# A two-layer convolution kernel: image loads issued by ScalarE, a shifted copy made by a transfer, inverses placed elsewhere

## Chip, core and metric

The kernel runs on one core of a Trainium2 chip. The metric is the device time of one execution in microseconds (us); the median of three runs is 3536.44 us (3534.05 to 3537.01).

## The reference

x is 16 images of 32 channels, 256 x 256, float32. Two residual layers, each on a group norm of x (16 groups of two channels):

```python
x = x + _L0(gn(x), ...)   # layer 0
x = x + _L1(gn(x), ...)   # layer 1

# layer 0: differences along h and w (last row, column zero), a 1x1 convolution of [x, dh, dw], and a
# spectral convolution that keeps 2 x 32 x 32 modes
feats = concatenate([x, dh, dw], axis=1)
diff_out = einsum('bchw,oc->bohw', feats, conv_w) + conv_b
xf = rfft2(x)
out_ft[:, :, :32, :32]  = einsum('bixy,ioxy->boxy', xf[:, :, :32, :32],  w1r + 1j * w1i)
out_ft[:, :, -32:, :32] = einsum('bixy,ioxy->boxy', xf[:, :, -32:, :32], w2r + 1j * w2i)
return diff_out + irfft2(out_ft)

# layer 1: a 3x3 convolution with padding 1, 32 -> 32 channels, and a bias
return conv_general_dilated(v, weight, (1, 1), ((1, 1), (1, 1))) + bias
```

## The kernel before

Three stages follow one another. `spectra` computes the statistics of the input and its low Fourier modes, `mixing` multiplies the modes with the spectral weights and puts them into DRAM, and `images` (L668 on) computes both layers, image by image. Only `images` is changed.

An image lies in SBUF with row r of each group of four image rows on partitions 32r to 32r + 31 (a partition is a channel there). It is cut into NC = 16 chunks of 16 image rows (128 partitions x 1024 values). Chunks 0 to 3 lie in `xe`, of which there are two, chunks 4 to 15 in `x1`, of which there is one. So the next image's chunk 4 cannot be loaded before this image's chunk 4 is final and stored. A load or store moves two chunks as four transfers of 256 KB (`start_load` L721, `store` L832; m = 0 to 7 counts the pairs).

A chunk passes in layer a through these steps:
- ScalarE, `produce` (L894): normalises into `hn` (L908 and, for one more column, L910; in layer 1 L914) and casts into `win` as float16 (L917). `win` is a ring of four chunks, so chunk k waits for the convolution of chunk k - 4.
- GpSimd, `low` (L869): the low part, `hn` minus the high part, into `win` (L873).
- VectorE, `skew` (L996 to 1001, `skews` L792): copies of `win` into `mid`, moved by one row for the upper 64 partitions and unmoved for the lower 64.
- TensorE, `layer0` (L1109) or `layer1` (L1142), each call half a chunk, p = 2k and 2k + 1. The half chunk with odd p reads copies of chunk k + 1 (`chunk_ready` L1100): in layer 0 ahead of the last six products, in layer 1 ahead of the first.
- VectorE, `evacuate` (L981): scales the result in PSUM and adds it to x in place (L985); after layer 0 `row_statistics` (L989, L992).

PSUM has three units of two banks; unit n waits until unit n - 3 is evacuated (`freed`). A unit is a chunk of either layer or one of the four inverses of an image (`invert` L1162: TensorE products in float32 from `gm`, then ScalarE L919 and VectorE L966 write `gi`, which layer 0 reads at L1121). The inverses of image b + 2 are made during layer 1 of image b, after chunks 2, 5, 8 and 11 (`INV` L68). `load_modes` (L726) fetches `gm` from DRAM, `constant_mode` (L977) corrects one value of it.

After layer 0 of an image come its statistics (`statistics` L1003): means over partitions by two tiny TensorE products (`mean` L1177, the first and the second each with a result of VectorE as input), a root on ScalarE (L942), some small VectorE operations, and then layer 1 can start. TensorE has half chunks 0 to 5 of the next image's layer 0 meanwhile, with the means after p = 1 and p = 2.

All programs are in order. Each engine has a body per image (`body`), two of which make one turn of a hardware loop (`turns` L805). On ScalarE the next image's chunks 0 to 3 follow this image's layer 0, and its chunks 4, 5 and 6 stand between chunks 12, 13 and 14 of layer 1 (L948). SyncE issues all transfers: the load of m = 7, the modes, `below0` (L847, one row group from the end of the ring), then stores of m = 0 to 7 with loads between them: b + 2's m = 0 and 1 after stores 1 and 2, b + 1's m = 2 to 6 after stores 3 to 7.

Of the kernel before, what the change touches and what calls it, by code (L numbers as in the profile page):

```python
# [58 lines left out]
GC = 4  # L59
# [7 lines left out]
EC = 4  # L67
INV = (2, 5, 8, 11)  # L68
# [599 lines left out]
def images(nc, x, cw, cb, w3, b3, t_inv_h, t_inv_w, mats, gmax, stat_d, modes_d, out):  # L668
    with ExitStack() as ctx:
# [38 lines left out]
        x_in = [sem(f"x1_in{i}") for i in range(2)]  # L708
        xe_in = [sem(f"xe_in{i}") for i in range(2)]
# [11 lines left out]
        def start_load(sp, b, par, m):  # L721
            for r in range(J):
                sp.dma_start(place(par, 2 * m, 2, slice(32 * r, 32 * r + 32)), rows(x, b, m)[r]
                             ).then_inc(xe_in[m] if m < 2 else x_in[m % 2], 16)
# [16 lines left out]
        lo_out = sem("win_lo")  # L741
        below0 = sem("below0")
# [7 lines left out]
        o_st = [sem(f"o_st{i}") for i in range(2)]  # L750
# [7 lines left out]
        stepped = sem("stepped")  # L758
        block = ctx.enter_context(nc.Block())
# [22 lines left out]
        def made(a, b, k):  # L782

            if a == 1:
                c = 16 + k if is_(b, B - 1) else 20 + k + max(0, k - 12)
            elif k >= EC + RING - 1 or is_(b, 0):
                c = k
            else:
                c = k - 16 if k < EC else 2 * k - 7
            return 32 * b + c, c % 2  # L790

        def skews(a, k):  # L792

            slot = k % RING
            g0 = GC * slot
            i = 1 if a == k == 0 else 0
            r = [(mid[a][0:64, :, g0 + i:g0 + GC, :], win[a][0:64, :, g0 + i:g0 + GC, :])]
            if slot < RING - 1:
                r.append((mid[a][64:128, :, g0 + 1:g0 + GC + 1, :], win[a][64:128, :, g0:g0 + GC, :]))
            else:  # L800
                r.append((mid[a][64:128, :, g0 + 1:GR, :], win[a][64:128, :, g0:GR - 1, :]))
                r.append((mid[a][64:128, :, 0:1, :], win[a][64:128, :, GR - 1:GR, :]))
            return r
# [11 lines left out]
        def _(sp):  # L815
# [4 lines left out]
            def load(b, par, m):  # L820

                if m < 2:
                    wait(sp, xe_in[m], 64 * b)
                    step_over()
                    wait(sp, o_st[m], 64 * (4 * (b - 2) + 1))
                else:
                    wait(sp, x_in[m % 2], 64 * (3 * b + (m - 2) // 2))
                    step_over()
                    wait(sp, o_st[m % 2], 64 * (4 * (b - 1) + m // 2 + 1))
                start_load(sp, b, par, m)  # L830

            def store(b, par, m):  # L832
                sp.wait_ge(freed, unit(1, b, 2 * m + 1)[0] + 1)
                step_over()
                for r in range(J):
                    sp.dma_start(rows(out, b, m)[r], place(par, 2 * m, 2, slice(32 * r, 32 * r + 32))
                                 ).then_inc(o_st[m % 2], 16)

            def body(b, par, more, inverts):

                load(b, par, NC // 2 - 1)
# [3 lines left out]
                sp.wait_ge(skewed[0], NC * b + NC)  # L845

                sp.dma_start(mid[0][0:32, :, 0:1, :], win[0][96:128, :, GR - 1:GR, :]).then_inc(below0, 16)  # L847
                for m in range(NC // 2):
                    store(b, par, m)
                    if inverts and m in (1, 2):  # L850
                        load(b + 2, par, m - 1)
                    if more and m > 2:
                        load(b + 1, 1 - par, m - 1)

            load(0, 0, 2)
            load(0, 0, 3)
            sp.wait_ge(inv_ps, IP)
            load_modes(sp, 1)
            for m in range(4, 7):
                load(0, 0, m)  # L860
            for m in range(2):
                load(1, 1, m)
            turns(sp, body)
            for i in range(2):
                sp.wait_ge(o_st[i], 64 * 4 * B)

        @block.gpsimd
        def _(pool):
# [8 lines left out]
            def body(b, par, more, inverts):  # L877
# [5 lines left out]
                for k in range(NC):  # L883
                    low(1, b, k)
                    if more and 12 <= k < 15:
                        low(0, b + 1, k - 8)
# [6 lines left out]
        def _(act):  # L893
            def produce(a, b, k, par):  # L894
# [7 lines left out]
                if a == 0:  # L902
                    if k < EC:
                        act.wait_ge(xe_in[k // 2], 64 * (b + 1))
                    else:
                        act.wait_ge(x_in[k // 2 % 2], 64 * (3 * b + (k // 2 - 2) // 2 + 1))
# [27 lines left out]
            def body(b, par, more, inverts):  # L934
                for k in range(EC + RING - 1, NC):
                    produce(0, b, k, par)
                if more:
# [18 lines left out]
            for i in range(IP):  # L956
                invert(1, i, 1)
            for k in range(EC, EC + RING - 1):
# [6 lines left out]
        def _(dve):  # L965
# [72 lines left out]
            def body(b, par, more, inverts):  # L1038
                for k in range(EC - 1, NC):
# [6 lines left out]
                    if inverts and k == 2 * EC:  # L1046
# [44 lines left out]
        def _(pe):  # L1091
# [275 lines left out]
```

## Time and profile before

| | us |
|---|---|
| median of three runs (lowest, highest) | 3536.44 (3534.05, 3537.01) |
| the profiled execution: its time | 3537.35 |
| its span, first to last instruction | 3535.5 |

| stretch of the span, us | TensorE busy | VectorE | ScalarE | GpSimd | granted clock | share of DMA engines |
|---|---|---|---|---|---|---|
| 0 to 980, spectra and mixing | 577.89 | 778.82 | 767.22 | 522.35 | 0.70 | 0.63 |
| 980 to 1080, set-up and start of `images` | 38.80 | 66.76 | 34.47 | 42.78 | 0.69 | 0.79 |
| 1080 to 3155 | 1876.63 | 1759.81 | 1141.68 | 922.36 | 0.96 | 0.49 |
| 3155 to 3536 | 331.03 | 292.36 | 189.39 | 164.47 | 0.93 | 0.47 |

Means and medians of single operations, from the profile's page: L873 on GpSimd 2154 ns; ScalarE's L908 1243 ns, L914 1242 ns and L917 1049 ns, and L910 379 ns; VectorE's L985 1283 ns and each of the two L992 of a chunk 0.68 us. From issue to landing: loads into `x1` 5.2 us, modes 6.4 us.

In a timeline row stand the start, the duration, the engine, the line, the operation and its tiles, how many instructions are merged (x), and in brackets the idle time of the engine before it with what ended it. A busy TensorE can be one at the lower clock: PEclk tells the granted clock as a share of full speed.

### The profile page before, as it was taken

How to read it: one execution, taken by the hardware profiler on the slowest of the kernel's cores; microseconds unless marked ns; L12 is line 12 of the kernel's file. 1: busy time of each engine (PE TensorE's matmuls, PEld its weight loads, DVE VectorE, ACT ScalarE, POOL GpSimd, SP SyncE). 2: the span in 40 equal slices, each digit the busy share in tenths (PEclk: the TensorE clock that was granted, in tenths of full speed). 3: DMA queues.
4: the chain of work that ended last, by engine and by line, in shares of the span. 5: the costliest groups of instructions: out<-in, count | busy, mean ns of one | idle time of the engine just before them, and what ended most of it. 6: DMA issues, size and time to landing. Idle time of an engine off the chain costs nothing.

```text
span 3535.5 us, 100423 instructions
## 1 busy us (share of the span) xinstructions
PE 2824.3 (80%) x40520; PEld 1775.0 (50%) x40520; DVE 2897.7 (82%) x5744; ACT 2132.8 (60%) x2593; POOL 1652.0 (47%) x648
## 2 busy tenths in 40 slices
PE   3767767743338999898898999889889989899897
PEld 3766666642213545545454554545455454545545
DVE  7999999945459788988889798887979888888875
ACT  5888888858726555555455555545555554555544
POOL 4777777730044444444444444434444443444533
PEclk9777677775569999999999999999999999999998
DMA  6666666636571728355372826436282644628154
GB/s 197 203 201 203 197 199 200 208 62 129 119 128 29 161 51 186 71 129 119 81 168 44 187 66 134 112 89 151 61 187 52 148 109 92 137 63 192 42 128 97
DMA packets 491724, 453.34 MB, mean 128 GB/s; under 512 B 45141, under 2 KB 488917, under 8 KB 491222
## 3 DMA queue, kind: packets, MB, share of 16 engines
q1 hardware_dynamic: 491222, 446.36, 52.8%
q8 instruction: 349, 5.72, 0.7%
q14 instruction: 153, 1.25, 0.1%
HBM read 294.73 MB, written 142.61 MB: 124 GB/s over the span
## 4 chain that ended last, share of the span: by engine, by line
issue 30%; POOL 23%; PE 8%; DVE 7%; ACT 1%; DMA 1%; SPq 0%; POOLq 0%; ACTq 0%; DVEq 0%
POOL im_win L873 23%; PE ps L1156 5%; DVE im_mid L1000 3%; DVE im_x L985 1%; DVE im_bs L992 1%; PE ps L1137 1%; PE ps L1129 1%; PE ps L1121 1%; DMA im_x<-in_x_dram 1%; PE ps L1172 0%; DVE im_gi L971 0%; ACT im_win L917 0%; DVE im_xe L985 0%; POOLq L872 0%; ACT im_hn L914 0%
## 5 line engine op out<-in xcount | busy, mean ns | idle before, releaser
L873 POOL TENSOR_TENSOR im_win<-im_hn,im_win 128x1024 f16<-128x1024 f32 (+1 forms) x512 | 1101.6, 2154 | 1405.5 <-ACT im_win L917 1396.9
L1156 PE MATMUL ps<-im_mid,im_lw 128*32 128x512 f16 x9792 | 1092.6, 382 | 175.1 <-DVE im_mid L1000 140.3
L1000 DVE COPY im_mid<-im_win 64x2080 f16<-64x2080 f16 (+2 forms) x1152 | 935.9, 822 | 195.9 <-POOL im_win L873 187.8
L1156 PE MATMUL ps<-im_win,im_lw 128*32 128x512 f16 x9216 | 1085.3, 396 | 0.0
L1156 PEld LDWEIGHTS ps<-im_mid,im_lw 128*32 128x32 f16 x9792 | 667.5, 99 | 585.6 <-DVE im_mid L1000 170.4
L258 POOL TENSOR_TENSOR sp_lo<-sp_xt,sp_hi 128x2048 f16<-128x2048 f32 x128 | 522.1, 4079 | 225.6 <-DVE sp_hi L411 187.6
L917 ACT CAST im_win<-im_hn 128x1024 f16<-128x1024 f32 (+1 forms) x512 | 536.9, 1049 | 16.2
L908 ACT ACTIVATE im_hn<-im_x,im_scc 128x1024 f32<-128x1024 f32 x192 | 238.7, 1243 | 500.3 <-PE ps L1137 360.1
L985 DVE SCALAR_TENSOR_TENSOR im_x<-ps,im_q,im_x 128x1024 f32<-128x1024 f32 x384 | 492.7, 1283 | 54.7 <-PE ps L1156 43.5
L1156 PEld LDWEIGHTS ps<-im_win,im_lw 128*32 128x32 f16 x9216 | 467.2, 100 | 3.3
L1137 PE MATMUL ps<-im_win,im_lw 128*64 128x512 f16 x1536 | 436.8, 393 | 9.1 <-DVE im_mid L1000 9.1
L1137 PE MATMUL ps<-im_mid,im_lw 128*64 128x512 f16 (+1 forms) x1728 | 439.1, 368 | 2.3 <-issue 2.3
L1129 PE MATMUL ps<-im_win,im_lwr 128*128 128x512 f16 x1536 | 430.1, 390 | 0.2 <-POOL im_win L873 0.2
L914 ACT ACTIVATE im_hn<-im_x,im_sc 128x1024 f32<-128x1024 f32 x192 | 238.5, 1242 | 197.8 <-PE ps L1156 195.6
L339 DVE BATCH_NORM_STATS2 sp_st<-sp_xt 128x6 f32<-128x512 f32 x512 | 335.6, 678 | 9.3 <-DMA sp_xt<-in_x_dram 9.3
L1121 PE MATMUL ps<-im_iw,im_gi 128*128 128x256 f16 x2048 | 321.3, 281 | 25.5 <-issue 19.4
L474 PE MATMUL ps_y<-sp_th,sp_hi 128*128 128x66 f16 x4096 | 300.5, 220 | 21.5 <-issue 12.6
L474 PEld LDWEIGHTS ps_y<-sp_th,sp_hi 128*128 128x128 f16 x4096 | 302.1, 123 | 22.9 <-issue 13.3
L277 ACT ACTIVATE sp_xt<-sp_xt,sp_sn 128x1024 f32<-128x1024 f32 x256 | 305.1, 1254 | 0.0
L474 PE MATMUL ps_y<-sp_th,sp_lo 128*128 128x66 f16 x2048 | 293.1, 221 | 0.1
L1121 PEld LDWEIGHTS ps<-im_iw,im_gi 128*128 128x128 f16 x2048 | 165.1, 101 | 228.8 <-issue 158.4
L1137 PEld LDWEIGHTS ps<-im_win,im_lw 128*64 128x64 f16 x1536 | 127.8, 109 | 283.4 <-issue 217.1
(128 smaller groups left out, 3663.5 us busy)
## 6 DMA issues: line engine op xcount, KB each, us to landing
sp_xt<-in_x_dram SPq DMA_DIRECT2D x128, 1024.0 KB, 5.9
im_x<-in_x_dram SPq DMA_DIRECT2D x384, 256.0 KB, 5.2
out_dram<-im_x SPq DMA_DIRECT2D x384, 256.0 KB, 4.5
im_xe<-in_x_dram SPq DMA_DIRECT2D x128, 256.0 KB, 5.3
out_dram<-im_xe SPq DMA_DIRECT2D x128, 256.0 KB, 3.9
modes<-sp_xi SPq DMA_DIRECT2D x256, 32.0 KB, 4.2
modes_scratch<-mx_g SPq DMA_DIRECT2D x16, 512.0 KB, 8.4
im_gm<-modes_scratch SPq DMA_DIRECT2D x32, 256.0 KB, 6.4
```

Source lines behind the costliest of these rows:

```text
L258: nc.gpsimd.tensor_tensor(lo[q % 2][:], xt[q][:], hi[q % NHI][:], ALU.subtract).then_inc(lo_out, 1)
L277: last = nc.scalar.activation(v, v, ACT.Identity, bias=sn[:, 1, q, g:g + 1], scale=sn[:, 0, q, g:g + 1])
L339: ins = nc.vector.bn_stats(st[:, c, :], xt[q][:, c].rearrange("p a w -> p (a w)"))
L474: last = nc.tensor.matmul(o, part[:, c, hh, wh * P:(wh + 1) * P], th[:, hl, hh, :], start=(k == 0), stop=(k == 5))
L873: nc.gpsimd.tensor_tensor(win[a][:, 1, g0:g0 + GC, X0:X0 + W + 1 - a], hn[h][:, :, 0:W + 1 - a], win[a][:, 0, g0:g0 + GC, X0:X0 + W + 1 - ...
L917: nc.scalar.copy(win[a][:, 0, g0:g0 + GC, X0:X0 + wd], hn[h][:, :, 0:wd]).then_inc(hi_out, 1)
L985: nc.vector.scalar_tensor_tensor(out=at, in0=ps[:, bank:bank + 2, :].rearrange("p a w -> p (a w)"), scalar=q[:, a:a + 1], in1=at, op0=ALU. ...
L1000: last = nc.vector.tensor_copy(to, of)
L1121: nc.tensor.matmul(ps[:, bank, W * i:W * (i + 1)], gi[par][:, r:r + J, :].rearrange("p h o -> p (h o)"), iw[:, hl, :], start=(i == hl == 0 ...
L1129: nc.tensor.matmul(ps[:, bank, W * at:W * (at + count)], lwr[:, wl].rearrange("p m o -> p (m o)"), rhs, start=False, stop=False, skip_grou ...
L1137: last = nc.tensor.matmul(ps[64 * half:64 * half + 64, bank, W * at:W * (at + count)], lw0[:, wl, half].rearrange("p m o -> p (m o)"), rhs ...
L1156: last = nc.tensor.matmul(ps[32 * j:32 * j + 32, bank, W * at:W * (at + count)], lw1[:, wl, j, dx, :], rhs, start=(dx == wl == xl == at == 0),
```

## The change

ScalarE issues all loads of images, SyncE keeps the stores and the modes. Each of the eight pairs gets its own semaphore for loads and for stores. In layer 0 VectorE no longer copies the lower 64 partitions of `mid`; a transfer on SyncE's queue (`shift`) moves partitions 0 to 31, the only ones of them that layer 0's weights use, and TensorE waits for it too. The next image's chunks 4 to 6 come after all of layer 1's chunks on ScalarE and GpSimd. Two of the four inverses go between layer 0 and layer 1 on TensorE, the others after chunks 4 and 9. The modes' load is the first of SyncE's work in layer 0, `constant_mode` comes at chunk 14 instead of 8. Both means come after p = 1.

```diff
-INV = (2, 5, 8, 11)
+INV = (-1, -1, 4, 9)
+INV_HI = (1, 2, 7, 12)
...
-        x_in = [sem(f"x1_in{i}") for i in range(2)]
-        xe_in = [sem(f"xe_in{i}") for i in range(2)]
+        x_in = [sem(f"x1_in{i}") for i in range(NC // 2)]
...
+        mid_in = [sem(f"mid_in{i}") for i in range(RING)]
...
-        o_st = [sem(f"o_st{i}") for i in range(2)]
+        o_st = [sem(f"o_st{i}") for i in range(NC // 2)]
...
             g0 = GC * slot
-            i = 1 if a == k == 0 else 0
-            r = [(mid[a][0:64, :, g0 + i:g0 + GC, :], win[a][0:64, :, g0 + i:g0 + GC, :])]
+            r = [(mid[a][0:64, :, g0:g0 + GC, :], win[a][0:64, :, g0:g0 + GC, :])] if a else []
...
+            def shift(b, k):
+
+                wait(sp, conv[0], 2 * NC * b + 2 * (k - RING + 1))
+                step_over()
+                sp.wait_ge(lo_out, made(0, b, k)[0] + 1)
+                g0 = GC * (k % RING)
+                sp.dma_start(mid[0][0:32, :, g0 + (k == 0):g0 + GC, :], win[0][0:32, :, g0 + (k == 0):g0 + GC, :]
+                             ).then_inc(mid_in[k % RING], 16)
...
             def body(b, par, more, inverts):
 
-                load(b, par, NC // 2 - 1)
                 if inverts:
                     sp.wait_ge(inv_ps, IP * (b + 2))
                     load_modes(sp, b + 2)
-                sp.wait_ge(skewed[0], NC * b + NC)
+                for k in range(7, NC):
+                    shift(b, k)
+                sp.wait_ge(conv[0], 2 * NC * b + 2 * (NC - RING) + 1)
 
                 sp.dma_start(mid[0][0:32, :, 0:1, :], win[0][96:128, :, GR - 1:GR, :]).then_inc(below0, 16)
+                if more:
+                    for k in range(EC):
+                        shift(b + 1, k)
                 for m in range(NC // 2):
                     store(b, par, m)
-                    if inverts and m in (1, 2):
-                        load(b + 2, par, m - 1)
-                    if more and m > 2:
-                        load(b + 1, 1 - par, m - 1)
-
-            load(0, 0, 2)
-            load(0, 0, 3)
+                    if more and m == NC // 2 - 2:
+                        shift(b + 1, 4)
+                if more:
+                    for k in (5, 6):
+                        shift(b + 1, k)
+
+            shift(0, 0)
+            shift(0, 1)
             sp.wait_ge(inv_ps, IP)
             load_modes(sp, 1)
-            for m in range(4, 7):
-                load(0, 0, m)
-            for m in range(2):
-                load(1, 1, m)
+            for k in range(2, 7):
+                shift(0, k)
...
                 for k in range(NC):
                     low(1, b, k)
-                    if more and 12 <= k < 15:
-                        low(0, b + 1, k - 8)
+                if more:
+                    for k in range(EC, EC + RING - 1):
+                        low(0, b + 1, k)
...
         def _(act):
+            def load(b, par, m):
+
+                wait(act, x_in[m], 64 * b)
+                step_over()
+                wait(act, o_st[m], 64 * (b - 1 if m < 2 else b))
+                start_load(act, b, par, m)
+
...
             def body(b, par, more, inverts):
                 for k in range(EC + RING - 1, NC):
                     produce(0, b, k, par)
+                    if k in (7, 9):
+                        load(b, par, 6 + (k == 9))
+                    if more and k in (12, 14):
+                        load(b + 1, 1 - par, (k - 12) // 2)
...
                 for k in range(NC):
                     produce(1, b, k, par)
-                    if inverts and k - 3 in INV:
-                        invert(b + 2, INV.index(k - 3), par)
-                    if more and 12 <= k < 15:
-                        produce(0, b + 1, k - 8, 1 - par)
-
+                    if more and k in (11, 12, 14, 15):
+                        load(b + 1, 1 - par, 2 + (11, 12, 14, 15).index(k))
+                    if inverts and k in INV_HI:
+                        invert(b + 2, INV_HI.index(k), par)
+                if more:
+                    for k in range(EC, EC + RING - 1):
+                        produce(0, b + 1, k, 1 - par)
+
+            for m in range(2, 4):
+                load(0, 0, m)
             scales(0, 0)
...
             for i in range(IP):
                 invert(1, i, 1)
+            for m in range(4, 6):
+                load(0, 0, m)
             for k in range(EC, EC + RING - 1):
                 produce(0, 0, k, 0)
...
-                    if inverts and k == 2 * EC:
+                    if inverts and k == NC - 2:
                         constant_mode(b + 2)
...
                         evacuate(0, b + 1, k + 1, 1 - par)
                     skew(1, b, k)
+                    if inverts and k:
+                        invert(b + 2, k - 1, par)
...
                 if k < NC:
                     pe.wait_ge(skewed[a], NC * b + k + 1)
+                if a == 0 and k < NC:
+                    pe.wait_ge(mid_in[k % RING], 16 * (NC // RING * b + k // RING + 1))
...
                     layer0(b + 1, p, 1 - par)
-                    if p in (1, 2):
-                        mean(b, p - 1)
+                    if p == 1:
+                        mean(b, 0)
+                        mean(b, 1)
...
+                if inverts:
+                    invert(b + 2, 0)
+                    invert(b + 2, 1)
                 for p in range(2 * NC):
                     layer1(b, p)
```

## Rows read from the trace of the kernel before

**Rows 1.** The root of the statistics (L942): count, durations, first and last start.
```profile
L942 ACT ACTIVATE im_sd<-ps_s,im_eps x16: 261/261/262, 1139.4 to 3451.9; 128x1 f32<-128x1 f32 x16
```

**Rows 2.** Timeline of TensorE: the starts of two half chunks of layer 0; an inverse and what follows.
```profile
2009.03 0.61 PE L1121 MATMUL ps<-im_iw,im_gi 128*128 128x256 f16 x4
...
2030.67 0.61 PE L1121 MATMUL ps<-im_iw,im_gi 128*128 128x256 f16 x4
...
2091.22 1.94 PE L1172 MATMUL ps<-im_ih,im_gm 128*32 128x256 f32 x32
2092.95 0.38 PE L1156 MATMUL ps<-im_mid,im_lw 128*32 128x512 f16 x1
```

**Rows 3.** Timeline of ScalarE, from layer 0 to the late load in layer 1.
```profile
2028.90 1.24 ACT L908 ACTIVATE im_hn<-im_x,im_scc 128x1024 f32<-128x1024 f32 x1 [1.41 <-PE ps L1137]
...
2068.74 1.24 ACT L914 ACTIVATE im_hn<-im_xe,im_sc 128x1024 f32<-128x1024 f32 x1 [1.46 <-DVE im_sc L1036]
...
2083.64 1.24 ACT L914 ACTIVATE im_hn<-im_x,im_sc 128x1024 f32<-128x1024 f32 x1 [5.42 <-PE ps L1156]
...
2087.55 1.24 ACT L914 ACTIVATE im_hn<-im_x,im_sc 128x1024 f32<-128x1024 f32 x1 [1.59 <-PE ps L1156]
...
2093.20 2.03 ACT L924 CAST im_gi<-ps 64x1024 f16<-64x1024 f32 x2 [3.33 <-PE ps L1172]
...
2130.54 1.24 ACT L908 ACTIVATE im_hn<-im_x,im_scc 128x1024 f32<-128x1024 f32 x1 [5.59 <-DMA im_x<-in_x_dram]
```

**Rows 4.** Timeline of TensorE: its gaps in one image, what follows each.
```profile
2003.47 0.61 PE L1121 MATMUL ps<-im_iw,im_gi 128*128 128x256 f16 x4 [3.71 <-issue]
...
2062.81 0.58 PE L1179 MATMUL ps_s<-im_mc,mats 128*128 128x1 f32 x2 [2.56 <-DVE im_mc L1011]
...
2066.60 0.38 PE L1179 MATMUL ps_s<-im_vv,mats 128*128 128x1 f32 x2
...
2076.47 0.61 PE L1156 MATMUL ps<-im_mid,im_lw 128*32 128x512 f16 x1 [3.68 <-DVE im_mid L1000]
...
2081.45 0.39 PE L1156 MATMUL ps<-im_mid,im_lw 128*32 128x512 f16 x1 [1.18 <-DVE im_mid L1000]
...
2140.86 0.39 PE L1156 MATMUL ps<-im_mid,im_lw 128*32 128x512 f16 x1 [4.75 <-DVE im_mid L1000]
...
2156.84 0.61 PE L1121 MATMUL ps<-im_iw,im_gi 128*128 128x256 f16 x4
```

**Rows 5.** Busy windows, just behind a gap; columns: PE, PEld, DVE, ACT, POOL, PEclk, DMA.
```profile
2076.50:2080.00 3.50, 3.50 (x36) 1.24 (x36) 3.49 (x3) 1.69 (x2) 3.50 (x2) 0.52 0.00 0
```

**Rows 6.** Timeline of VectorE: a chunk, the last evacuation, copies beside GpSimd, an inverse.
```profile
2023.24 1.28 DVE L985 SCALAR_TENSOR_TENSOR im_x<-ps,im_q,im_x 128x1024 f32<-128x1024 f32 x1
...
2025.77 1.39 DVE L1000 COPY im_mid<-im_win 64x2080 f16<-64x2080 f16 x2
...
2058.84 1.28 DVE L985 SCALAR_TENSOR_TENSOR im_x<-ps,im_q,im_x 128x1024 f32<-128x1024 f32 x1
...
2062.60 0.16 DVE L1011 TENSOR_TENSOR im_mc<-im_mv,im_b3p 128x1 f32<-128x1 f32 x1
...
2073.24 3.18 DVE L1000 COPY im_mid<-im_win 64x2080 f16<-64x2080 f16 x2 [2.98 <-POOL im_win L873]
...
2109.60 2.46 DVE L971 TENSOR_TENSOR im_gi<-ps,im_gi 64x1024 f16<-64x1024 f32 x2
```

**Rows 7.** Timeline of SyncE's queue: two loads of four transfers, the `below0` transfer.
```profile
1998.42 4.27 SPq L723 DMA_DIRECT2D im_x<-in_x_dram  x4
...
2051.09 0.68 SPq L847 DMA_DIRECT2D im_mid<-im_win  x1
...
2121.82 3.10 SPq L723 DMA_DIRECT2D im_x<-in_x_dram  x4
```

**Rows 8.** Transfers by line, issue to landing: `below0` (L847), then stores (L836).
```profile
DMA to landing us min/median/max: 1.9/1.9/2.0
...
DMA to landing us min/median/max: 2.7/4.4/7.0
```

More of the change, by code:

```diff
@@ L723, in start_load @@
                 sp.dma_start(place(par, 2 * m, 2, slice(32 * r, 32 * r + 32)), rows(x, b, m)[r]
-                             ).then_inc(xe_in[m] if m < 2 else x_in[m % 2], 16)
+                             ).then_inc(x_in[m], 16)
         def load_modes(sp, b):
@@ L758, in images @@
         stepped = sem("stepped")
+        stepped_a = sem("stepped_a")
         block = ctx.enter_context(nc.Block())
@@ L784, in made @@
             if a == 1:
-                c = 16 + k if is_(b, B - 1) else 20 + k + max(0, k - 12)
-            elif k >= EC + RING - 1 or is_(b, 0):
-                c = k
+                c = 16 + k if is_(b, B - 1) else 20 + k
             else:
-                c = k - 16 if k < EC else 2 * k - 7
+                c = k - 16 if k < EC and not is_(b, 0) else k
             return 32 * b + c, c % 2
@@ L818, in step_over @@
                 sp.sem_inc(stepped, 1)
[L820 to L830, printed above, removed]
             def store(b, par, m):
@@ L836, in store @@
                     sp.dma_start(rows(out, b, m)[r], place(par, 2 * m, 2, slice(32 * r, 32 * r + 32))
-                                 ).then_inc(o_st[m % 2], 16)
+                                 ).then_inc(o_st[m], 16)
+            def shift(b, k):
[5 more added lines that the diff above has]
+                             ).then_inc(mid_in[k % RING], 16)
             def body(b, par, more, inverts):
-                load(b, par, NC // 2 - 1)
                 if inverts:
@@ L844, in body @@
                     load_modes(sp, b + 2)
-                sp.wait_ge(skewed[0], NC * b + NC)
+                for k in range(7, NC):
+                    shift(b, k)
+                sp.wait_ge(conv[0], 2 * NC * b + 2 * (NC - RING) + 1)
                 sp.dma_start(mid[0][0:32, :, 0:1, :], win[0][96:128, :, GR - 1:GR, :]).then_inc(below0, 16)
+                if more:
+                    for k in range(EC):
+                        shift(b + 1, k)
                 for m in range(NC // 2):
                     store(b, par, m)
-                    if inverts and m in (1, 2):
-                        load(b + 2, par, m - 1)
-                    if more and m > 2:
-                        load(b + 1, 1 - par, m - 1)
-            load(0, 0, 2)
-            load(0, 0, 3)
+                    if more and m == NC // 2 - 2:
[5 more added lines that the diff above has]
+            shift(0, 1)
             sp.wait_ge(inv_ps, IP)
             load_modes(sp, 1)
-            for m in range(4, 7):
-                load(0, 0, m)
-            for m in range(2):
-                load(1, 1, m)
+            for k in range(2, 7):
+                shift(0, k)
             turns(sp, body)
-            for i in range(2):
-                sp.wait_ge(o_st[i], 64 * 4 * B)
+            for i in range(NC // 2):
+                sp.wait_ge(o_st[i], 64 * B)
         @block.gpsimd
@@ L893, in _, with step_over @@
         def _(act):
+            def step_over():
+                act.sem_inc(stepped_a, 1)
+            def load(b, par, m):
[3 more added lines that the diff above has]
+                start_load(act, b, par, m)
             def produce(a, b, k, par):
@@ L902, in produce @@
                 if a == 0:
[L903 to L906, printed above, removed]
+                    act.wait_ge(x_in[k // 2], 64 * (b + 1))
                     s, t = scc[par][:, 0:1], scc[par][:, 1:2]
```

## Prediction

> **What bounds the kernel now.** First the stage windows (the small table above): 980 us are the spectra and the mixing, which nothing here touches, 100 us set the third stage up, and the rest is sixteen images with TensorE busy nearly all the time. The span of 3535.5 us lies in a run of 3537.35, 1.9 us around it; that run is 0.9 above the median of 3536.44. The root for the deviation is taken once an image, from 1139.42 to 3451.92 us: 154.2 us an image [rows 1]. How much of this does TensorE need? From the first half chunk of layer 0 at 2009.03 to the twelfth at 2030.67 are 11 of 1.97 us, so a chunk takes 3.93 [rows 2]; in layer 1 ScalarE, released chunk by chunk, starts at 2083.64 and 2087.55, the same [rows 3]. 32 chunks are 125.9 us; an inverse takes 1.73 (2091.22 to 2092.95 [rows 2]), four take 6.9; the two means take 0.58 and 0.38 [rows 4]. That is 133.7 us, so 20.5 us of an image are lost. The brackets on TensorE's rows show at what [rows 4], and the granted clock shows a second price: 0.52, its lower level of 1.2 GHz, in the 3.5 us after a gap of 3.68 [rows 5]. Four places hold the loss [rows 4]:
> - **The loop turn**, every second image: 3.71 us idle and then 5.56 for a chunk of 3.93 (2003.47 to 2009.03 [rows 2]): 5.3 us, 2.65 an image.
> - **The mean**: 2.56 us idle before 2062.81, then 3.79 to 2066.60 for a mean and a half chunk that need 2.5: 3.9 us.
> - **The start of layer 1**: half chunk 1 starts at 2081.45. Half chunk 0 could have started at 2072.8 (2076.47 less 3.68), so 8.65 us stand for 1.97: 6.7 lost.
> - **The late load**: 4.75 us idle before 2140.86, and 15.98 from there to 2156.84 for seven half chunks worth 13.8: 6.9 us. ScalarE stands 5.59 us for the x load of the next image's chunk 4 [rows 3], and all behind it is late.
>
> These make 20.2 of the 20.5 us.
>
> **The late load** goes. Chunks 4 to 6 of the next image are now normalised after all of layer 1, when their load has long landed: 6.9 us back. What is late next comes below.
>
> **The lower copy as a transfer.** In layer 0 VectorE's chunk (evacuation, statistics, two copies) runs from 2023.24 to 2025.77 + 1.39 = 2027.16 [rows 6]: 3.92 us against TensorE's 3.93, no slack. It loses one of the two copies, 0.7 us. TensorE does not run faster for it: its half chunks are evenly 1.97 from the first, 2009.03, on, when VectorE had nothing behind it. What goes is VectorE's lateness. Chunk 15's convolution ended at about 2056.3 (2062.81 less 2.56, less two half chunks); its evacuation began at 2058.84, 2.5 us late, and the mean's input was ready at 2062.76 [rows 6], 3.9 us behind that. The copies can still fall behind a GpSimd operation: a pair of them took 3.18 us beside one, not 1.39 [rows 6]. So I keep a lateness x of 0 to 1.6 us (0.8). The Trainium skill's rule agrees (SBUF — State Buffer, "Who interferes with whom"): a VectorE copy in a two-port mode and a GpSimd instruction lock each other out for a whole instruction. If every copy met one, x would be 1.6 throughout and an image 0.8 us longer than in my sum.
>
> **The means together.** With C15 for the end of that convolution, the mean's input is ready at C15 + 4.1 + x and TensorE is there at C15 + 3.9; between the means TensorE waits for a copy and two small operations, 0.75. Loss 0.95 + x = 1.7 us, not 3.9, and the second mean ends at C15 + 6 + x, not at 2066.98 = C15 + 10.7.
>
> **Inverses 0 and 1 ahead of layer 1.** From the second mean to ScalarE's first layer-1 chunk 1.8 us pass (2066.98 to 2068.74 [rows 3]), from there 7.7 to TensorE's start. Layer 1 could start at C15 + 15.5 + x; TensorE ends half chunk 5 at C15 + 13.3 + x and has 3.5 us of inverses then: no gap. But the inverses' evacuations (2.03 on ScalarE [rows 3], 2.46 on VectorE [rows 6], twice each) now stand between the first chunks' work. Walking the three programs with these durations, half chunk 0 waits 0.4 us for a PSUM bank of the next image, half chunk 4 0.4 for inverse 1's, half chunk 5 0.7 for its copies, and 1.4 more if these meet GpSimd. 3.0 us (1.5 to 5), not 6.7.
>
> **Loads on ScalarE.** Four transfers hold the issuing queue 3.1 us, up to 4.27 [rows 7]; eight loads are 26 us an image, on an engine that stands 1.41 us a chunk in layer 0 [rows 3]. Four are there (after chunks 7, 9, 12, 14); each delays the next chunks, by up to 2.8 us. What hides that: with S the end of convolution k-4, chunk k leaves GpSimd at S + 4.9 (2.7 for three ScalarE operations, 2.15 for one of GpSimd), and TensorE wants its shifted rows at S + 11.0 (two chunks, a half chunk and the 1.2 us ahead of their use). **The new transfer** lies on that path: issue 0.68; the nearest one, in the chip too but a quarter as large, lands in 1.9, stores in 4.4, at most 7.0 [rows 7, 8]. I take 2.5, ends 2.0 and 7.0. Then it lands at S + 7.4, and S + 10.2 behind a load: hidden. At 7.0 it is 1 to 3 us late at four places; I put 0.5 us an image. The Trainium skill (DMA: Bandwidth & Descriptors, "Queues, rings and completion order") has a rule against this split: a DMA engine's semaphore write lands only after all its earlier writes, across its queues. By it a transfer beside a load lands with the load, at about S + 10.5, still half a microsecond early, and the sum stays.
>
> **Waits for stores.** In layer 1 loads 2 to 5 stand after chunks 11, 12, 14, 15 and wait for stores 2 to 5. Take C8 = 0: C9 = 3.9, C10 = 9.6 (an inverse between), C11 = 13.5, C13 = 21.4, C15 = 29.3. Load 3 waits for store 3 to 4.4 and issues to 7.6; inverse 3 is read to 9.6; chunk 13 leaves GpSimd at 14.1, its copies end at 15.5, just when wanted. 0.5 us for this. VectorE evacuates chunk 11 to 16.8, store 5 issues to 20.1 and lands at 23.7. Load 5, for which ScalarE is free at 19.7, issues from 23.7 to 26.9; behind it are the next image's chunks 4 to 6, out of GpSimd at 31.8, 34.3 and 37. VectorE, in order, stands at chunk 4's copy to 31.8, evacuates 14 to 33.8, copies 5, evacuates 15 to 36.3. SyncE sends transfer 4 (lands 34.2), store 7 (waits for 15, issues to 39.6) and only then **transfer 5**, which lands at 42 to 44. TensorE wants transfer 4 at 32.5 and, 1.7 late, transfer 5 at 38.4: 1.7 + 4.6 = 6.3 us, some 7.5 with the clock. After a loop turn it comes 5.3 us later and waits 1.2. Mean 4.4 us an image: the new stall.
>
> **The modes' load** is 1.3 us of SyncE ahead of transfer 7, which has over 4. TensorE's 16 waits for transfers stand beside others: half chunks with one wait and with three both take 1.97. Cost nothing.
>
> **Sum** an image: 2.65 + 1.7 + 3.0 + 0.5 + 0.5 + 4.4 = 12.75, not 20.5: 7.7 us. Fourteen images: 108. The fifteenth has no inverses: 5. The last: 2. The first image's chunk 4 stands behind eight transfers on ScalarE: 5 lost. Net 110: 3537.4 - 110 = 3427 us, 3426.5 on the median's scale.
>
> **Rivals.** (1) The turn's stall is hidden: store 5 lands within 3 us and transfer 5 in 2.0, the turn costs 1 us, layer 1's start 1.5: 7 lost, 13 us an image, 3340 to 3385. For it: loads and stores issue side by side now. (2) The turn eats most of the gain: landings of 7.0 and load issues of 4.3 put it at about 10 us: 2 an image, 3465 to 3529. (3) No change, within 7 us. (4) **Slower**: the same chain (store 5, load 5, GpSimd, evacuation 15, store 7, transfer 5), each link at its upper end (7.0, 4.3, and the modes' 6.4 for transfer 5): half chunk 9 ends at 50.5, not 37.2, 13.3 us and 3 of clock, 11 after a loop turn, mean 13.4; 1.3 more an image than now, and 5 at the start: 3560. It decides from a turn of 12.1 us. For it: every link waits in order behind a queue; against: the typical rows are 4.4 and 3.1.
>
> **Numbers.** Forecast's case (3385 to 3465) 0.50, (1) 0.14, (2) 0.18, (3) 0.05, (4) 0.13. Faster 0.82, same 0.05, slower 0.13; 0.2%, 7 us, is about what can be told from no change. Range 3350 to 3530: it leaves out the slower case and the best end of (1).
>
> **What would show it.** ScalarE's wait for the x load gone; the mean's idle time under 1.5; no low clock at layer 1's start; VectorE waiting for GpSimd at the next image's chunk 4; TensorE waiting for the transfer in half chunks 7 and 9, most without a loop turn. I am wrong if it waits in every chunk of layer 0, if copies after chunk 12 of layer 1 are late, or if an image takes over 152 us.

## The result

The changed kernel takes 3635.01 us, median of 4 runs (3623.02 to 3650.77), against 3535.65 for the kernel before (median of 4): a ratio of 1.0284 with a 95% interval of 1.0243 to 1.0325. It is slower by 2.8%, about 99 us, where 3427 us was forecast with an upper end of 3530. Its profiled execution took 3623.02 us, the lowest of the four, with a span of 3621.2.

The root of the statistics again, as [rows 1]:

```profile
L954 ACT ACTIVATE im_sd<-ps_s,im_eps x16: 261/261/263, 1142.3 to 3535.9; 128x1 f32<-128x1 f32 x16
```

(3535.9 - 1142.3) / 15 = 159.6 us an image, 5.4 more than before; 15 of them are 81 us, and the start is 3 us later. So the loss lies in the images, and the 12.75 us that an image was to lose have become 25.9. TensorE's gaps in one image, without a loop turn in it, which answer to [rows 4]:

```profile
2101.18 0.38 PE L1202 MATMUL ps_s<-im_mc,mats 128*128 128x1 f32 x2 [1.58 <-DVE im_mc L1030]
2102.36 0.38 PE L1202 MATMUL ps_s<-im_vv,mats 128*128 128x1 f32 x2 [0.79 <-DVE im_vv L1037]
2121.96 0.39 PE L1179 MATMUL ps<-im_mid,im_lw 128*32 128x512 f16 x1 [0.35 <-DVE im_mid L1019]
2124.45 0.39 PE L1179 MATMUL ps<-im_mid,im_lw 128*32 128x512 f16 x1 [0.35 <-DVE im_gi L990]
2130.14 0.40 PE L1179 MATMUL ps<-im_mid,im_lw 128*32 128x512 f16 x1 [3.54 <-DVE im_mid L1019]
2175.58 0.39 PE L1179 MATMUL ps<-im_mid,im_lw 128*32 128x512 f16 x1 [2.38 <-DVE im_gi L990]
2180.67 0.39 PE L1179 MATMUL ps<-im_mid,im_lw 128*32 128x512 f16 x1 [2.95 <-DVE im_mid L1019]
2210.61 0.60 PE L1160 MATMUL ps<-im_win,im_lw 128*64 128x512 f16 x1 [7.23 <-DMA im_mid<-im_win]
```

The busy windows behind the means, behind the gap of 3.54 us and behind that of 7.23 (columns as in [rows 5]; `PEclk`, the granted clock, is 0.54, 0.56 and 0.50):

```profile
2102.80:2106.00 3.20, 3.20 (x14) 0.94 (x13) 2.82 (x12) 0.47 (x2) 0.00 (x0) 0.54 0.00 0
2130.10:2134.00 3.90, 3.87 (x42) 1.60 (x46) 3.84 (x6) 0.00 (x0) 0.00 (x0) 0.56 0.09 20
2212.00:2215.60 3.60, 3.60 (x15) 1.24 (x13) 3.40 (x5) 2.58 (x3) 0.78 (x1) 0.50 0.52 116
```

Each is at or near the lower level of 1.2 GHz. A stretch of 3.9 us at 0.56 does the work of 2.2, which is the 1.7 us of low clock in the table. With this image's other half chunks worth 1.97 us, the loss divides so:

| place | before, us | forecast, us | after, us | how the value after is worked out |
|---|---|---|---|---|
| the means | 3.9 | 1.7 | 3.8 | 2099.60 to the first inverse at 2112.03 is 12.4 us, for four half chunks and two means worth 8.6 |
| start of layer 1 | 6.7 | 3.0 | 6.5 | 2112.03 + 3.5 to half chunk 5 at 2130.14 is 14.6 for 9.8, and 1.7 of low clock behind it |
| middle of layer 1 | 6.9 (the late load) | 0.5 | 7.8 | 2130.14 to the next layer-0 half chunk 6 at 2196.20 is 66.1 for 56.6, less that 1.7 |
| the turn, without a loop turn | 0 | 7.5 | 9.7 | 2196.20 to half chunk 10 at 2212.03 is 15.8 for 7.9, and 1.7 of low clock |

The sum is 27.8 us, and from root to root this image takes 161.6 for the 133.7 of work. The gaps are much the same in the other images: 3.5 us at the start of layer 1, 6.6 to 8.5 at the turn where no loop turn stands in it. The trace shows five loop turns in the 15 intervals; these five images take 158.2 to 161.5 us from first mean to first mean, the others, but for the last, 159.6 to 164.5.

**The middle of layer 1.** ScalarE's rows, its own and those of its queue (ACTq):

```profile
2160.51 1.24 ACT L922 ACTIVATE im_hn<-im_x,im_sc 128x1024 f32<-128x1024 f32 x1 [2.52 <-POOL im_win L872]
2161.78 1.05 ACT L925 CAST im_win<-im_hn 128x1024 f16<-128x1024 f32 x1
2168.28 2.62 ACTq L723 DMA_DIRECT2D im_x<-in_x_dram  x4
2171.01 2.03 ACT L932 CAST im_gi<-ps 64x1024 f16<-64x1024 f32 x2 [8.18 <-issue]
```

Chunk 12 is done at 2162.8, load 3 starts 5.5 us later. It waits for store 3, which SyncE had issued so (the second row is the time to landing of these four transfers):

```profile
2158.78 3.47 SPq L823 DMA_DIRECT2D out_dram<-im_x  x4
...
DMA to landing us min/median/max: 4.7/6.1/7.2
```

Store 3 takes about as long in other images: in seven of them its median is 5.5 to 6.2 us. The median of all stores is 4.4 before [rows 8] and 4.6 now. Load 2 had gone out at 2158.07 beside them. Inverse 3 is read behind load 3, its bank comes free late (2.38 us of TensorE), and chunk 13, behind both, is late for its copies (2.95 us).

**The turn.** Chunk 15 ends at 2181.5, load 5 starts at 2188.73, and behind it stands all else:

```profile
2188.73 1.84 ACTq L723 DMA_DIRECT2D im_x<-in_x_dram  x4
2190.81 1.24 ACT L916 ACTIVATE im_hn<-im_x,im_scc 128x1024 f32<-128x1024 f32 x1 [9.31 <-issue]
```

VectorE waits for the next image's chunk 4 and evacuates chunks 14 and 15 behind it. Its rows of the changed kernel in this stretch:

```profile
2195.61 0.70 DVE L1019 COPY im_mid<-im_win 64x2080 f16<-64x2080 f16 x1 [5.89 <-POOL im_win L872]
2196.35 1.28 DVE L1004 SCALAR_TENSOR_TENSOR im_x<-ps,im_q,im_x 128x1024 f32<-128x1024 f32 x1
...
2199.02 1.28 DVE L1004 SCALAR_TENSOR_TENSOR im_x<-ps,im_q,im_x 128x1024 f32<-128x1024 f32 x1
```

The queue of SyncE sends transfer 4, store 7, and then transfers 5 and 6:

```profile
2195.61 0.61 SPq L832 DMA_DIRECT2D im_mid<-im_win  x1
2200.54 3.06 SPq L823 DMA_DIRECT2D out_dram<-im_x  x4
2204.22 2.30 SPq L832 DMA_DIRECT2D im_mid<-im_win  x2
```

The landing of those two transfers, of the next one (issued at 2208.51, behind the modes' load of 2206.80), and then of the seven from 2217.3 to 2242.2, in the same layer 0:

```profile
DMA to landing us min/median/max: 6.2/6.3/6.4
...
DMA to landing us min/median/max: 6.6/6.6/6.6
...
DMA to landing us min/median/max: 2.4/2.6/4.6
```

The transfer itself is as cheap as estimated, 2.4 to 2.6 us, where no other transfer has just gone out. Behind store 7 and beside ScalarE's load it takes 6.3, behind the modes' load 6.6, and of the seven the three that go out up to 3.6 us behind one of ScalarE's loads take 4.4 to 4.6. That fits the rule of the Trainium skill named in the prediction (DMA: Bandwidth & Descriptors, "Queues, rings and completion order"), that a DMA engine's semaphore write comes after all its earlier writes. No row shows single DMA engines, so this is agreement, not proof.

### The profile page after: what moved, and what is told of

Same layout as the page of the kernel before. It is cut to its first block, busy times and chain, and to the rows that moved or that the text cites. A ratio compares the mean times of both kernels' runs of the same rounds, so it can differ in the third digit from the quotient of the medians.

```text
span 3621.2 us, 101594 instructions
## 1 busy us (share of the span) xinstructions
PE 2846.0 (79%) x40520; PEld 1762.4 (49%) x40520; DVE 2889.1 (80%) x5488; ACT 2133.6 (59%) x2593; POOL 1671.0 (46%) x648
## 4 chain that ended last, share of the span: by engine, by line
issue 30%; POOL 23%; PE 8%; DVE 6%; DMA 2%; ACT 1%; ACTq 1%; POOLq 0%; SPq 0%; DVEq 0%
POOL im_win L872 23%; PE ps L1179 5%; DVE im_mid L1019 2%; DVE im_x L1004 1%; PE ps L1160 1%; DVE im_bs L1011 1%; PE ps L1152 1%; DMA out_dram<-im_x 1%; PE ps L1144 1%; DMA im_mid<-im_win 1%; ACTq L723 1%; ACT im_win L925 0%; PE ps L1195 0%; POOLq L871 0%; ACT im_gi L932 0%
## 5 line engine op out<-in xcount | busy, mean ns | idle before, releaser
L872 POOL TENSOR_TENSOR im_win<-im_hn,im_win 128x1028 f16<-128x1028 f32 (+1 forms) x512 | 1120.6, 2189 | 1474.2 <-ACT im_win L925 1470.3
L1019 DVE COPY im_mid<-im_win 64x2080 f16<-64x2080 f16 (+2 forms) x896 | 914.8, 1033 | 178.2 <-POOL im_win L872 167.7
L1179 PEld LDWEIGHTS ps<-im_mid,im_lw 128*32 128x32 f16 x9792 | 651.0, 98 | 574.1 <-DVE im_mid L1019 142.8
L925 ACT CAST im_win<-im_hn 128x1028 f16<-128x1028 f32 (+1 forms) x512 | 536.9, 1049 | 16.2
L1160 PE MATMUL ps<-im_win,im_lw 128*64 128x512 f16 x1536 | 446.2, 400 | 104.3 <-DMA im_mid<-im_win 96.8
L1160 PE MATMUL ps<-im_mid,im_lw 128*64 128x512 f16 (+1 forms) x1728 | 448.4, 375 | 0.0
L475 PEld LDWEIGHTS ps_y<-sp_th,sp_hi 128*128 128x128 f16 x4096 | 304.6, 124 | 20.2 <-issue 10.6
```

The costliest lines, as they stand in the source:

```text
L475: last = nc.tensor.matmul(o, part[:, c, hh, wh * P:(wh + 1) * P], th[:, hl, hh, :], start=(k == 0), stop=(k == 5))
L872: nc.gpsimd.tensor_tensor(win[a][:, 1, g0:g0 + GC, X0:X0 + W + 1 - a], hn[h][:, :, 0:W + 1 - a], win[a][:, 0, g0:g0 + GC, X0:X0 + W + 1 - ...
L925: nc.scalar.copy(win[a][:, 0, g0:g0 + GC, X0:X0 + wd], hn[h][:, :, 0:wd]).then_inc(hi_out, 1)
L1019: last = nc.vector.tensor_copy(to, of)
L1160: last = nc.tensor.matmul(ps[64 * half:64 * half + 64, bank, W * at:W * (at + count)], lw0[:, wl, half].rearrange("p m o -> p (m o)"), rhs ...
L1179: last = nc.tensor.matmul(ps[32 * j:32 * j + 32, bank, W * at:W * (at + count)], lw1[:, wl, j, dx, :], rhs, start=(dx == wl == xl == at == 0),
```

## The experiments

Three theories stood at the start, and each expectation below says what a run should show under each. Theory A: ScalarE, in order, waits for stores; inverse 3 and the next image's chunks 4 to 6 stand behind these waits, and transfer 5 (theory A2) behind store 7. Theory B: the transfer costs in itself. Theory C: the inverses ahead of layer 1 cost more than the gap they fill. Ratios are to the kernel before, run beside each, with 95% intervals.

**late_loads**

```diff
-                    if more and k in (11, 12, 14, 15):
-                        load(b + 1, 1 - par, 2 + (11, 12, 14, 15).index(k))
+                    if more and k in (12, 14, 15):
+                        load(b + 1, 1 - par, 2 + (12, 14, 15).index(k))
...
                     for k in range(EC, EC + RING - 1):
                         produce(0, b + 1, k, 1 - par)
+                    load(b + 1, 1 - par, 5)
```

> Edit: on ScalarE the loads of pairs 2 to 5 of the next image come one place later (after chunks 12, 14, 15 of layer 1 and after the next image's chunk 6), all else as in the changed kernel. Theory A (an in-order ScalarE waits for stores: load 3 for store 3 with inverse 3 behind it, load 5 for store 5 with the next image's chunks 4 to 6 behind it): an image loses the 8 us in the middle of layer 1 and some of the 9.7 at the turn, 7 to 10 us an image, so 3490 to 3530 us. Theory B (the transfer into mid costs in itself, every chunk or at the turn): no more than 1 us an image, 3620. Theory C (the two inverses ahead of layer 1 crowd VectorE): no change, 3630.

Measured: 3497.98 us, 0.9895 (0.987 to 0.992): 137 us less than the changed kernel, by places of loads alone, and 1% faster than the kernel before. Theory A holds, theory B alone cannot be. In the image from 2203.76 on there is one gap of 0.61 us between the start of layer 1 and the loop turn. The image before it, without a loop turn, keeps more: 1.90 us for copies, then 2.48 and 1.30 for the transfer. All waits for the transfer are still 42.6 us, so the turn is shorter and not gone.

```profile
2285.31 0.39 PE L1180 MATMUL ps<-im_mid,im_lw 128*32 128x512 f16 x1 [0.61 <-DVE im_mid L1020]
...
2147.20 0.40 PE L1161 MATMUL ps<-im_win,im_lw 128*64 128x512 f16 x1 [2.48 <-DMA im_mid<-im_win]
```

Store 3 goes out here 2.25 us ahead of load 2, not 0.7 behind it, and lands in 4.2 us (median of its four), not 6.1.

**shift_first**

```diff
                     if more and m == NC // 2 - 2:
-                        shift(b + 1, 4)
-                if more:
-                    for k in (5, 6):
-                        shift(b + 1, k)
+                        for k in (4, 5, 6):
+                            shift(b + 1, k)
```

> Edit: on SyncE transfers 5 and 6 of the next image go out ahead of store 7, behind transfer 4. Theory A2 (transfer 5 waits in SyncE's queue behind store 7 and then lands behind its data): the stall of 7.23 us at half chunk 9 falls below 2 and the low clock after it goes, 7 us in images without a loop turn, 2 in the others, 4.5 us an image, 3560 to 3580 us. Theory B (a transfer lands late wherever it is issued): under 1 us an image, 3620 to 3635. Theory C: no change.

Measured: 3590.72 us, 1.0151 (1.0133 to 1.0169): 44 us less, where A2 expected 55 to 75. All waits of TensorE for the transfer are 63.3 us, not gone; in the changed kernel they were 96.8. The group of waits (sum in us, count, longest):

```profile
PE ps L1158 <- DMA im_mid<-im_win: 63.3, 20, 8.9
```

**both** (the two edits above together)

> Edit: both of the above. Theory A with A2: the sum of the two, 12 to 15 us an image, 3420 to 3460 us, under the kernel before. Theory B: 3620. If the two stalls share one cause (the late chunk 5 out of GpSimd), less than the sum, 3470 to 3500.

Measured: 3495.69 us, 0.989 (0.987 to 0.9911), the same as late_loads and inside what was expected for one shared cause. So what shift_first gave, late_loads had given already. With the loads later, the place behind store 7 no longer decides: in this kernel SyncE issues transfers 4 to 6 at 2145.80 behind store 6, chunk 4 having left GpSimd at 2140.75, while load 5 goes out on ScalarE at 2142.69; TensorE still waits. The row of SyncE's queue of that kernel:

```profile
2145.80 4.79 SPq L832 DMA_DIRECT2D im_mid<-im_win  x3
```

and its matmul that waits:

```profile
2153.63 0.64 PE L1159 MATMUL ps<-im_win,im_lw 128*64 128x512 f16 x1 [3.43 <-DMA im_mid<-im_win]
```

**load3_later**: `k in (11, 13, 14, 15)` for load places, nothing else.

> Edit: the changed kernel with load 3 one chunk later (after chunk 13 of layer 1), so inverse 3 is read before it. If the wait for store 3 ahead of inverse 3 makes the loss in the middle of layer 1: 8 us an image less there, the turn stays: 3510 to 3540 us. If the time is only handed on to the turn: 3590 to 3620.

Measured: 3563.75 us, 1.0063 (1.0032 to 1.0093): 71 us less, 5 us an image, between the two bands that were expected. The gap for the inverse (2.38) is gone, but not all 8 us come back: load 3 now delays chunk 14, a gap of 4.43 us in one image and 0.64 in the next, and the turn stays, with 5.24.

```profile
2167.28 0.39 PE L1179 MATMUL ps<-im_mid,im_lw 128*32 128x512 f16 x1 [4.43 <-DVE im_mid L1019]
```

**load5_later**: load 5 as in late_loads, the others as in the change.

> Edit: the changed kernel with load 5 behind the next image's chunk 6. If the wait for store 5 ahead of the next image's chunks 4 to 6 makes the turn's stall: 7 us in images without a loop turn, 2 in others, the middle of layer 1 stays: 3550 to 3580 us. If the turn's stall is the transfer's own landing beside stores and loads: 3600 to 3630.

Measured: 3585.45 us, 1.0132 (1.0095 to 1.0168): 50 us less, just outside what was expected. The middle's gaps stay, the turn's fall from 7.23 to 0.47 and 2.69. Late_loads gives 137 us, these two alone 71 and 50. The remaining 16 are not divided: late_loads also moves loads 2 and 4, and load 3 by one place more.

**inv_old**

```diff
-INV = (-1, -1, 4, 9)
-INV_HI = (1, 2, 7, 12)
+INV = (2, 5, 8, 11)
+INV_HI = (5, 8, 11, 14)
...
-                    if inverts and k:
-                        invert(b + 2, k - 1, par)
...
-                if inverts:
-                    invert(b + 2, 0)
-                    invert(b + 2, 1)
```

> Edit: the four inverses back behind chunks 2, 5, 8 and 11 of layer 1 on TensorE, read by ScalarE after chunks 5, 8, 11 and 14, as in the kernel before; all else as changed. Theory C (the inverses ahead of layer 1 cost more than the gap they fill): the start of layer 1, which loses about 7.5 us now, gives 3 to 4 back, and inverse 3 now stands behind load 4 instead of load 3: 3540 to 3590 us. Theory A: the start of layer 1 gives back 1 to 2 us, but load 4 and its wait for store 4 now stand ahead of the reading of inverse 3, so the middle stays as bad: 3600 to 3640.

Measured: 3570.9 us, 1.0096 (1.0082 to 1.0111): 64 us less, as theory C has it. But the edit also takes inverse 3 away from load 3, so it does not separate the theories. The next one does.

**ll_inv_old** (late_loads with inv_old's edit)

> Edit: late_loads with the four inverses back behind chunks 2, 5, 8 and 11 of layer 1. Theory A (in the changed kernel the old places helped only because inverse 3 no longer stood behind load 3's wait): now that no load waits ahead of an inverse, the early inverses are worth their 3.5 us of TensorE in the gap, and putting them back is slower or equal to late_loads, 3498 to 3540 us. Theory C (the early inverses crowd VectorE and ScalarE at the start of layer 1 by more than they fill): faster again by 3 us an image, 3450 to 3470 us.

Measured: 3468.15 us, 0.9813 (0.9794 to 0.9832): 30 us less than late_loads. Theory C holds as well: the early inverses still cost 2 us an image. In both kernels a load is issued just ahead of inverse 3, but ScalarE's row of that inverse waits for TensorE (3.45 and 3.29 us), so it is no wait for a store that makes the difference.

**ll_copy** (late_loads, VectorE's copy instead of the transfer)

```diff
-            r = [(mid[a][0:64, :, g0:g0 + GC, :], win[a][0:64, :, g0:g0 + GC, :])] if a else []
+            i = 1 if a == k == 0 else 0
+            r = [(mid[a][0:64, :, g0 + i:g0 + GC, :], win[a][0:64, :, g0 + i:g0 + GC, :])]
...
-                if a == 0 and k < NC:
-                    pe.wait_ge(mid_in[k % RING], 16 * (NC // RING * b + k // RING + 1))
...
-                for k in range(7, NC):
-                    shift(b, k)
```

> Edit: late_loads with VectorE's copy of the lower 64 partitions in layer 0 instead of the transfer (no transfer into mid but below0). Theory D (the transfer is worth having: VectorE 0.7 us a chunk lighter): the copy makes VectorE late again, the mean's idle time grows by 1 us and its low clock returns, 3510 to 3530 us. Theory E (the transfer costs more at the turn and after loads than it gives): 3450 to 3490 us.

Measured: 3514.07 us, 0.9936 (0.9919 to 0.9952): by the medians the transfer is worth 16 us, by the ratios 14, and the two intervals just touch. The sign is theory D's. The mean's idle time is back at 2.56, once 4.84, as a row of TensorE in this kernel shows:

```profile
2210.28 0.58 PE L1178 MATMUL ps_s<-im_mc,mats 128*128 128x1 f32 x2 [4.84 <-DVE im_mc L1008]
```

**b_late**: the kernel before with one part of the change.

```diff
-                c = 16 + k if is_(b, B - 1) else 20 + k + max(0, k - 12)
-            elif k >= EC + RING - 1 or is_(b, 0):
-                c = k
-            else:
-                c = k - 16 if k < EC else 2 * k - 7
+                c = 16 + k if is_(b, B - 1) else 20 + k
+            else:
+                c = k - 16 if k < EC and not is_(b, 0) else k
...
-                    if more and 12 <= k < 15:
-                        produce(0, b + 1, k - 8, 1 - par)
+                if more:
+                    for k in range(EC, EC + RING - 1):
+                        produce(0, b + 1, k, 1 - par)
```

(`low` on GpSimd likewise.)

> Edit: the kernel before, with only the next image's chunks 4 to 6 moved behind all of layer 1's chunks on ScalarE and GpSimd; loads stay on SyncE. My reading of the late load (6.9 us of an image, none of it put back, as nothing on ScalarE waits for a store then): 3430 to 3455 us. If chunk 4 to 6 come late for layer 0 and VectorE stands at their copies, half of it is lost again: 3480 to 3510.

Measured: 3459.55 us, 0.9784 (0.9762 to 0.9805): 77 us, 5.1 an image instead of 6.9, just outside the first band. The gap of 4.75 us is gone, one of 2.00 is left in its place:

```profile
2120.52 0.39 PE L1156 MATMUL ps<-im_mid,im_lw 128*32 128x512 f16 x1 [2.00 <-DVE im_mid L1000]
```

**b_late_inv** (b_late with both means together and two inverses ahead of layer 1)

> Edit: b_late with both means after half chunk 1 and the inverses ahead of layer 1 and behind chunks 4 and 9, as in the change. Theory A: another 2 to 3 us an image, 3395 to 3420 us. Theory C: as b_late or slower by up to 3 us an image, 3440 to 3490 us.

Measured: 3485.9 us, 0.9858 (0.9841 to 0.9874): 26 us slower than b_late, no load on ScalarE in it. The gap behind two inverses is as long as the changed kernel's 3.54:

```profile
2229.75 0.39 PE L1159 MATMUL ps<-im_mid,im_lw 128*32 128x512 f16 x1 [3.53 <-DVE im_mid L1001]
```

**b_late_mean** (b_late with both means after half chunk 1)

```diff
-                    if p in (1, 2):
-                        mean(b, p - 1)
+                    if p == 1:
+                        mean(b, 0)
+                        mean(b, 1)
```

> Edit: b_late with both means after half chunk 1 of the next image. It starts layer 1's chain about 1 to 2 us earlier, and TensorE stands 1.4 us between the means: 3445 to 3460 us. If the second gap costs as much as it gives: 3460 to 3470.

Measured: 3446.81 us, 0.9741 (0.9716 to 0.9766), the fastest median of all. The gap ahead of layer 1 is 1.22 us in one image and 1.96 in the next, not 3.68 [rows 4]; the one after it is 2.78, where it was 1.18:

```profile
2189.39 0.38 PE L1156 MATMUL ps<-im_mid,im_lw 128*32 128x512 f16 x1 [1.22 <-issue]
2194.31 0.39 PE L1156 MATMUL ps<-im_mid,im_lw 128*32 128x512 f16 x1 [2.78 <-DVE im_mid L1000]
```

**b_mean_inv1**: b_late_inv with `INV = (-1, 4, 7, 10)`, one inverse ahead of layer 1.

> Edit: b_late_mean with one inverse (not two) ahead of layer 1 and the others behind chunks 4, 7 and 10. If each inverse ahead of layer 1 costs more on VectorE and ScalarE than it fills on TensorE: between b_late_mean (3447) and b_late_inv (3486), 3460 to 3475 us. If only the second one crowds the start, and the first fills the gap: 3425 to 3447 us.

Measured: 3456.61 us, 0.9766 (0.9749 to 0.9782), between the bands expected. By ratio that is 0.0025 above b_late_mean, inside the intervals, and two inverses are 0.0117 above. One inverse there shows no gain and, if anything, costs little; with two the loss comes. Where the other inverses stand differs a little too (4, 7, 10 here; 4 and 9 there).

**ll_copy_inv_old**: ll_copy with inv_old's edit.

> Edit: ll_copy with the inverses in their old places; against b_late it differs in that ScalarE issues the loads, in the means' place and in when the modes are loaded. If loads on ScalarE cost nothing once none of them waits: within 5 us of b_late's 3460. If their issue time or their place costs: 3475 to 3495. The transfer's worth is then the distance to ll_inv_old's 3468: 15 us, as between late_loads and ll_copy, would put it at 3484.

Measured: 3474.13 us, 0.9827 (0.9799 to 0.9854), at the lower end of the band for a cost of the loads. Against b_late_mean it differs by loads on ScalarE and by the modes' places: 27 us, though no load keeps inverse 3 or the next image waiting for a store. The trace shows where TensorE stands: its waits for copies in layer 0 (L1134) are 45.5 us in 20 waits, in b_late_mean (L1137) 9.2 in 3. In one of them ScalarE issues load 6 between chunks 7 and 8, chunks 8 and 9 follow each other closely on GpSimd (2290.82 and 2293.33), VectorE's three copies for chunk 7 run beside them, and TensorE waits:

```profile
2284.11 3.78 ACTq L723 DMA_DIRECT2D im_x<-in_x_dram  x4
...
2290.40 5.15 DVE L997 COPY im_mid<-im_win 64x2080 f16<-64x2080 f16 x3
...
2295.60 0.40 PE L1134 MATMUL ps<-im_win,im_lw 128*64 128x512 f16 x1 [2.45 <-DVE im_mid L997]
```

This points to the issue time of loads in layer 0. It is read from the rows and not tried by itself, and a gap of 1.84 us at 2176.07 has no load close before it. Against ll_inv_old the transfer is worth 6 us here, less than its 16 with the early inverses, and inside the intervals.

**The parts together**, from the kernel before: chunks 4 to 6 late -77, the means together -13 (inside the intervals), two inverses ahead of layer 1 +39, loads on ScalarE with the modes' places +27, the transfer -6 to -16, and the places of loads, with their waits for stores, +137: +97 to +107 us. Measured +99. Most of these steps form one chain of kernels, so they must add up to nearly the measured difference. The only step taken from another pair is the +39 of the two inverses; along the chain itself, from ll_copy_inv_old to ll_copy, it is +40, and with the transfer in place (ll_inv_old to late_loads) +30. So the steps are sizes in this order, and some of them depend on each other.

## Why the prediction was wrong, step by step

- **The late load** is right in kind: moving chunks 4 to 6 removes it. It gives 5.1 us an image alone, not 6.9.
- **Waits for stores, middle of layer 1**, is the step that failed most: 0.5 us put down, 7.8 measured. I had all its links (store 3, load 3, inverse 3, chunk 13) and placed the copies at 15.5 "just when wanted", a chain without slack booked as nearly free. With convolution 8 due at 2159.6 the load was to start 4.4 us later, at 2164.0; it started at 2168.28. Two lengths were wrong. VectorE was taken as on time in layer 1, but its pairs of copies beside GpSimd took 2.65 to 3.19 us, not 1.40, so evacuation 7 began at 2157.26, 1.6 us behind the end of convolution 7 (2155.67, where ScalarE starts chunk 11), and store 3 at 2158.78. And store 3 landed in 6.1 us, not 4.4, with load 2 issued 0.7 us ahead of it on the other queue. VectorE's rows:

```profile
2150.16 3.19 DVE L1019 COPY im_mid<-im_win 64x2080 f16<-64x2080 f16 x2
...
2154.58 2.65 DVE L1019 COPY im_mid<-im_win 64x2080 f16<-64x2080 f16 x2
2157.26 1.28 DVE L1004 SCALAR_TENSOR_TENSOR im_x<-ps,im_q,im_x 128x1024 f32<-128x1024 f32 x1
```

- **The turn**: the chain was right link by link (load 5, chunk 4, VectorE's stand, store 7, transfer 5), the size 9.7 instead of 7.5, since transfer 5 took 6.3 us and not 2.5. After a loop turn it waited 1.08 to 2.70 where I had 1.2. The slower rival was this chain with upper ends, with a chance of 0.13 and 3560 us. The result is on its side and 75 us beyond it, for another reason: the turn stayed below the rival's size, and the middle, which it left out, made the rest.
- **The start of layer 1**: 3.0 expected, 6.5 measured, and the early inverses a loss of 39 us, not a gain. ScalarE's inverse reads bunch chunks 3, 4 and 5 together, GpSimd then works with pauses of only 0.15 and 0.29 us from 2122.67, and VectorE's three copies for chunk 3, among them, took 4.45 us where I had 1.4 or 2.8. GpSimd's rows of the changed kernel:

```profile
2122.67 2.07 POOL L872 TENSOR_TENSOR im_win<-im_hn,im_win 128x1024 f16<-128x1024 f32 x1 [2.21 <-ACT im_win L925]
2124.89 2.07 POOL L872 TENSOR_TENSOR im_win<-im_hn,im_win 128x1024 f16<-128x1024 f32 x1 [0.15 <-ACT im_win L925]
2127.25 2.20 POOL L872 TENSOR_TENSOR im_win<-im_hn,im_win 128x1024 f16<-128x1024 f32 x1 [0.29 <-ACT im_win L925]
```

  and VectorE's row of these copies:

```profile
2125.63 4.45 DVE L1019 COPY im_mid<-im_win 64x2080 f16<-64x2080 f16 x3
```

  That the bunching is the cause is read from these rows, not tried by itself; that the second inverse is, was.
- **The means**: 1.58 and 0.79 us idle, 2.37 where 1.7 was expected, but no gain on TensorE, as I had counted no low clock after short gaps: the window behind them is at 0.54. What the early second mean gives shows in b_late_mean, at the start of layer 1.
- **The lower copy** was right in sign: 6 to 16 us of gain, and in most of layer 0 the landing is hidden. **Loads on ScalarE** were not: hidden there, said the prediction, and some 27 us stay even with their waits moved. The rows of ll_copy_inv_old point to their issue time in layer 0; that the modes' load has no share in it is not tried.
- **Slips in the sums**: the prediction put a loop turn in every second image, the trace has five in 15 intervals. So a turn costs 1.8 us an image and not 2.65, and its stall at the turn, by its own two sizes, is 5.4 and not 4.4; in the forecast the two nearly cancel. The 20.2 us of loss explained before are then 19.3 of 20.5. The mean of the slower rival's 16.3 and 11 is 13.65, not 13.4, and half chunk 5 ends at C15 + 13.9 + x, not 13.3. None of these changes which case wins.
- **Its signs**: VectorE's wait for GpSimd at chunk 4 (5.89 us) and the wait for the transfer at half chunk 9 came as foretold. The low clock at the start of layer 1 did not go (0.56). Two of its three signs of being wrong came: copies after chunk 12 were late (2.95 us), and an image takes 159.6 us, over 152.

## What to carry to other kernels

A load moved to a computing engine's queue takes its wait along. Ask for each such wait what stands behind it in that engine's order, and give the chain that frees the buffer (evacuation, store, landing) its slow lengths, not its medians. If a chain fits "just when wanted", book the full stall as one end of the range. And try each part of a bundled change alone: here two of its parts, the next image's chunks behind the layer and the means together, make 3446.8 us, 2.6% under the kernel before, while all of it is 2.8% over.

## What was not expected of the hardware

- A store issued 0.7 us behind a load on another engine's queue took 6.1 us to land (5.5 to 6.2 in seven other images) and 4.2 where it went out ahead of that load, in late_loads; the median of all stores is 4.6, against 4.4 with all transfers on one queue. A transfer inside the chip took 6.2 to 6.6 us just behind such traffic and 2.4 to 2.6 without.
- Gaps of 1.58 and 0.79 us, 0.4 us of work between them, were followed by the lower clock (0.54), as a single gap of 2.56 us was before (0.50 from 2062.80 to 2066.00).
- A bundle of four loads held ScalarE's queue 1.82 to 5.01 us, with a median of 1.96 over 69 of them. Before, SyncE's queue was held 2.65 to 4.27 us by such a bundle, with a median of 3.18 over 65.
